# Batch 1 of additive-attention scores in pieces of 2048 rows, with one softmax behind the last piece

## What was changed

Batch 1 is computed as batch 0 is: 308 pieces of 2048 rows, tokens in natural order over three score banks. The 308 pieces of the last rows, their units, sums and tanhs are gone, and so are the mask and coefficient copies made for them. All of batch 1's softmax stands behind the last piece, with its products on GpSimd and one bias copy on ScalarE. The fourth weight job (quantise and transpose 128 rows of the feed-forward weights) moves from piece 125 (batch 0) to 268, later ones shift by some pieces: five jobs instead of six start in batch 0, ten instead of nine in batch 1. The plan is laid out with batch 0's durations throughout.

```diff
-    PIECES = 3 * STAGE
-    PER_B, LAST = STAGE, 2 * STAGE
-    WIDTH = (S, S - 512, 512)
+    PER_B, PIECES = STAGE, 2 * STAGE
...
-        JOB_AT = (50, 66, 100, 125, 268, 286, 396, 412, 428, 444, 460, 474, 488, 502, 516)
+        JOB_AT = (50, 66, 100, 268, 290, 390, 406, 422, 438, 454, 470, 486, 502, 518, 532)
...
-        MSTD_AT, SD_AT, SCOL_AT = 520, 536, LAST + 4
+        MSTD_AT, SD_AT, SCOL_AT = 520, 545, PIECES - 10
...
         def make_plan():
-            step, exp_e, clamp = (1.91, 1.49), (1.9, 1.5), (1.25, 1.0)
-            poly, recip, prod, pooled = (8.4, 6.5), (12.9, 9.75), (2.25, 1.75), (4.7, 3.6)
+            step, exp_e, clamp = 1.9, 1.9, 1.25
+            poly, recip, prod, pooled = 8.35, 12.87, 2.25, 4.65
...
             def x_recip(g):
-                d = poly[g % 2][:, 0:WIDTH[PHASE_OF[g] // EC]]
+                d = poly[g % 2]
...
+            pool.wait_ge(scol_ready, 1)
+            for c in range(Q4):
+                products, e3, cr = tail_products(c)
+                pool.wait_ge(exp_done, Q4 + c + 1)
+                if c >= 2:
+                    pool.wait_ge(soft_step, 3 * Q4 + c - 1)
+                nc.gpsimd.tensor_tensor(products, e3.unsqueeze(1).to_broadcast([P, 2, Q4, KG * 32]),
+                                        cr.unsqueeze(2).to_broadcast([P, 2, Q4, KG * 32]), ALU.mult)\
+                  .then_inc(prod_ready, 1)
...
-                    nc.scalar.activation(slot(a)[:, 0:WIDTH[bt]], feat[:, ph % 2, 0:WIDTH[bt]], ACT.Tanh,
+                    nc.scalar.activation(slot(a), feat[:, ph % 2, :], ACT.Tanh,
                                          bias=atxt[:, e, bt * T + t:bt * T + t + 1]).then_inc(tanh_done, 1)
-            for u, (first, n) in enumerate(UNITS):
-                at = (u + 1) % NSLOT * SLOT
-                unit = ring[:, at:at + n * 512]
-                act.wait_ge(sums_ready, first + n - LAST)
-                nc.scalar.activation(unit, unit, ACT.Tanh).then_inc(tanh_done, 1)
-                if u in EXP_AFTER:
-                    exp_scores(*EXP_AFTER[u])
-            act.wait_ge(shifted, Q4 * B + 1)
-            nc.scalar.activation(e_last, e_last, ACT.Exp).then_inc(exp_done, 1)
+            act.wait_ge(masks_step, MASK_STEPS)
+            act.wait_ge(scored, PIECES)
+            nc.scalar.activation(rho_sb[:, 1, :], bank(1), ACT.Identity, bias=negm[:, 1, 1:2]).then_inc(rho_copied, 1)
+            for c in range(Q4):
+                exp_scores(1, c)
...
+            def tail_den(c):
+                _, e3, _ = tail_products(c)
+                dve.wait_ge(exp_done, Q4 + c + 1)
+                v.tensor_reduce(den[:, BT:TILES].rearrange("p (r c) -> p r c", c=Q4)[:, :, c], e3, AX, ALU.add)
+
+            def tail_num(c):
+                products, _, _ = tail_products(c)
+                dve.wait_ge(prod_ready, c + 1)
+                v.tensor_reduce(num[:, :, BT:TILES].rearrange("p n (r c) -> p n r c", c=Q4)[:, :, :, c], products, AX, ALU.add)\
+                 .then_inc(soft_step, 1)
...
-                if p >= LAST:
-                    add_text(p)
...
-            dve.wait_ge(soft_step, 3 * Q4 * B)
-            link(weighted_mean(0, TILES - Q4))
-            soft_last()
-            dve.wait_ge(soft_step, 3 * Q4 * B + 3)
-            weighted_mean(TILES - Q4, TILES).then_inc(soft_done, 1)
+            dve.wait_ge(soft_step, 3 * Q4)
+            link(weighted_mean(0, BT))
+            dve.wait_ge(scored, PIECES)
+            for k in (0, 2):
+                v.tensor_scalar(rho_sb[:, k, :], bank(k), negm[:, k, 1:2], None, ALU.add).then_inc(rho_copied, 1)
+            for c in range(Q4):
+                soft_shift(1, c)
+                if c:
+                    tail_den(c - 1)
+                if c >= 2:
+                    tail_num(c - 2)
+            tail_den(Q4 - 1)
+            for c in (Q4 - 2, Q4 - 1):
+                tail_num(c)
+            dve.wait_ge(soft_step, 4 * Q4)
+            weighted_mean(BT, TILES).then_inc(soft_done, 1)
...
-            pe.wait_ge(shifted, Q4 * B)
-            transpose_last()
-
-            keep_warm(140)
+            pe.wait_ge(scol_ready, 1)
+            pe.wait_ge(wq_copied, NJOB)
+            pe.wait_ge(feat_ready, len(FEATS))
+            keep_warm(20)
+            pe.wait_ge(rho_copied, 2 * KG)
+            for c in range(Q4):
+                transpose_scores(1, c)
+            keep_warm(240)
```

More of the change, by code:

```diff
@@ L47, in flamingo_gated_block @@
     GROUPS = (3, 4, 4, 4, 4, 4, 4, 4)
+    MASK_STEPS = 1 + PHASES + sum(len(set(GROUPS[ph:ph + EC])) for ph in range(0, PHASES, EC))
     LIMIT = 10.5
@@ L114, in flamingo_gated_block @@
         wcb_bc = aux[:, 4736:4736 + 2 * EC * P].rearrange("p (c k m) -> p c k m", c=2, k=EC)
-        prod_last = aux[:, 6272:6272 + 2 * Q4 * JT * GB].rearrange("p (c t n) -> p c t n", c=2, t=Q4)
-        prod = aux[:, 6272:6272 + 2 * Q4 * KG * 32].rearrange("p (c t n) -> p c t n", c=2, t=Q4)
+        prods = [aux[:, at:at + 2 * Q4 * KG * 32].rearrange("p (c t n) -> p c t n", c=2, t=Q4) for at in (6272, 4096)]
         sd_bc = aux[:, 4096:4608].rearrange("p (k c) -> p k c", k=EC)
@@ L305, in flamingo_gated_block @@
         BEHIND = 12
[L307 to L319, removed]
         def slot(a):
@@ L341, in flamingo_gated_block @@
             turns = {3: (-17, -9, 16, 26), 4: (10, 22, 34, 52), 5: (20, 30, 40, 50)}.get(ph, (10, 20, 30, 40))
-            for part in range(Q4 if ph < EC + 2 else Q4 - 1):
+            for part in range(Q4):
                 if ph:
@@ L346, in flamingo_gated_block @@
                 FEATS.append((ph // EC, ph % EC, part, ph % 2, part * 512))
[L347 to L360, removed]
         def feats_for(ph):
-            return sum(bt * EC + e <= ph for bt, e, part, _, _ in FEATS[:-2])
+            return sum(bt * EC + e <= ph for bt, e, part, _, _ in FEATS)
         JOBS = [("gu", i) for i in range(IC)] + [("d", i) for i in range(EC)]
         NJOB = len(JOBS)
-        JOB_AT = (50, 66, 100, 125, 268, 286, 396, 412, 428, 444, 460, 474, 488, 502, 516)
+        JOB_AT = (50, 66, 100, 268, 290, 390, 406, 422, 438, 454, 470, 486, 502, 518, 532)
         QUANT_AT = {at + k: (job, k) for job, at in enumerate(JOB_AT) for k in range(4)}
@@ L404, in make_plan @@
                 starts.append(clock)
-                clock += exp_e[bt]
-                for t in tokens(ph):
+                clock += exp_e
+                for t in range(4 * GROUPS[ph], T):
                     if len(acts) >= EARLY:
-                        clock += step[bt]
+                        clock += step
                     acts.append((bt, clock, ("act", ph, t)))
@@ L420, in make_plan @@
                       (QUANT_AT, 0.95), (WCOPY_AT, 0.7), (RHO_AT, 0.7), (SHIFT_AT, 1.1), (SUMS_AT, 3.4))
-            chores = sorted((when(p), cost) for table, cost in tables for p in table if EARLY <= p < LAST)
+            chores = sorted((when(p), cost) for table, cost in tables for p in table if EARLY <= p < PIECES)
             def run(cost):
@@ L437, in make_plan @@
                     free = max(free, when(EXP_P[ph]) + 4.0)
-                ops.append((run(poly[bt] + (clamp[bt] if first else 0.0)), "poly", g))
-                if bt and ends[0] - recip[bt] - 1.0 < free < ends[0] + 3.5:
+                ops.append((run(poly + (clamp if first else 0.0)), "poly", g))
+                if bt and ends[0] - recip - 1.0 < free < ends[0] + 3.5:
                     while chores and chores[0][0] <= ends[0] + 3.5:
@@ L468, in flamingo_gated_block @@
         PLAN, X_OPS = make_plan()
-        assert len(PLAN) == LAST and all(k[0] == "act" for k in PLAN[:EARLY])
+        assert len(PLAN) == PIECES and all(k[0] == "act" for k in PLAN[:EARLY])
         ACT_NO, POS, FIRST_ACT, ACTS_TO = {}, {}, {}, [0] * (PHASES + 1)
@@ L506, in store_out, with tail_products @@
               .then_inc(out_stored[n % 3], 16)
+        def tail_products(c):
+            e3 = e_sb[:, c, :].rearrange("p (r t) -> p r t", r=Q4)
+            return prods[c % 2], e3, crow[:, :, 1, :]
         @block.sync
@@ L539, in _ @@
             weight_in(0)
-            for p in range(LAST):
+            for p in range(PIECES):
                 if p in STATS_AT:
@@ L638, in _ @@
                     n = min(32, T - 32 * k)
-                    pool.dma_start(maski[32 * part:32 * part + n, k, 0:1], q_mask[0:1, 32 * k:32 * k + n].rearrange("b g -> g b"),
+                    pool.dma_start(maski[32 * part:32 * part + n, k, :], q_mask[:, 32 * k:32 * k + n].rearrange("b g -> g b"),
                                    allow_slow_non_contiguous=True).then_inc(mask_in, 16)
[L641 to L648, removed]
             steps = [1]
@@ L707, in pooled_terms @@
                 ph = PHASE_OF[g]
-                width = WIDTH[ph // EC]
-                e = E_HOME[ph][:, 0:width]
+                e = E_HOME[ph]
                 pool.wait_ge(lead_ready, g + 1)
@@ L713, in pooled_terms @@
                 pool.wait_ge(poly_step, 4 * (g + 1) + 4)
```

(147 more changed lines are left out.)

119 lines of the change are left out of this document (18 added, 101 removed).

## What the kernel has to compute

```python
# x (2, 2048, 512), ctx (2, 77, 512); S = 2048 rows, T = 77 text tokens, D = 512
xn   = layernorm(x)
h    = tanh(ctx @ Ws [token t] + xn @ W [row s] + b)     # (batch, S, T, D)
rho  = h @ w ; masked ; att = softmax(rho, over the 77 tokens)
txt  = att @ ctx
ws, bs = tanh(txt . Wcw + bcw), tanh(txt . Wcb + bcb)    # one number for each row
x    = x + tanh(g_xattn) * (ws * xn + bs)
x    = x + tanh(g_ffn) * quantised_ffn(layernorm(x))     # 512 -> 1408 -> 512, scales over all of x
...
```

## Baseline

| | |
|---|---|
| median of three runs | 1323.65 us |
| profiled execution, and its span | 1323.92 us, 1322.1 us |
| busy: TensorE, VectorE, ScalarE, GpSimd | 1123.5, 1211.8, 1151.4, 316.1 us |
| `L835` tanh of 2048 and 1536 rows, x483 | 816.9 us |
| `L841` tanh of the last rows, 6144 elements at a time, x27 | 134.8 us |
| `L1074` sums for the last rows, x308 | 123.2 us |
| `L1100` reciprocals, x31 | 350.1 us |
| `L1540`, `L1505` score matmuls, without and with the last rows | 694.6, 91.5 us |
| granted TensorE clock, 546.6 to 935 us, 935 to 1070 us | 1.00, 0.87 |

### Profiler output for the unedited kernel

The page is one execution under the profiler, slowest core; times in us unless marked ns, Lnnn a source line. Parts: engine busy times, 40 slices in busy tenths (PEclk is TensorE's granted clock), DMA queues, the critical chain, the costliest instruction groups (busy, mean ns, idle before and its releaser), DMA issues. The chain is left out here.

```text
span 1322.1 us, 17460 instructions
## 1 busy us (share of the span) xinstructions
PE 1123.5 (85%) x7031; PEld 349.9 (26%) x7053; DVE 1211.8 (92%) x1307; ACT 1151.4 (87%) x768; POOL 316.1 (24%) x257
## 2 busy tenths in 40 slices
PE   7898689787867967799898898898667689999998
PEld 5321112121211211122121222122111164444443
DVE  7799999999999999998989999999999949888777
ACT  4999999999999986999999989999999965554695
POOL 7108952232222222042232222433000000000000
PEclk9999989899999999899999999999898899999999
DMA  7000001100001000000000101000000015732296
GB/s 233 1 17 1 32 25 56 56 25 0 25 26 31 17 17 17 1 0 1 17 16 20 36 27 40 0 1 4 22 1 1 1 41 159 198 81 81 70 357 218
DMA packets 45493, 65.15 MB, mean 49 GB/s; under 512 B 19387, under 2 KB 21451, under 8 KB 45413
## 3 DMA queue, kind: packets, MB, share of 16 engines
q1 hardware_dynamic: 44128, 63.72, 15.2%
q10 hardware_dynamic: 197, 0.32, 0.1%
q0 software_dynamic: 1088, 0.01, 0.1%
HBM read 46.20 MB, written 14.16 MB: 46 GB/s over the span
## 5 line engine op out<-in xcount | busy, mean ns | idle before, releaser
L835 ACT ACTIVATE big<-big,atxt 128x1536 f32<-128x1536 f32 (+1 forms) x483 | 816.9, 1774 | 45.5 <-PE ps L1540 44.7
L1540 PE MATMUL ps<-big,wslide 128*32 128x512 f32 x3448 | 529.2, 614 | 102.4 <-ACT big L835 97.1
L1100 DVE RECIPROCAL big<-big 128x1536 f32<-128x1536 f32 (+1 forms) x31 | 350.1, 11293 | 0.3
L1540 PEld LDWEIGHTS ps<-big,wslide 128*32 128x32 f32 x3448 | 97.7, 110 | 454.8 <-ACT big L835 347.4
L1540 PE MATMUL ps<-big,xflat 128*32 128x512 f32 x864 | 165.4, 631 | 30.5 <-DVE big L1100 20.2
L1673 PE MATMUL ps<-aux,wgu 128*128 128x512 bf16 x666 | 146.0, 379 | 0.7
L1444 PE MATMUL ps<-big,aux 128*128 128x512 f32 x256 | 142.3, 646 | 1.5 <-ACT big L746 1.2
L841 ACT ACTIVATE big<-big 128x6144 f32<-128x6144 f32 (+1 forms) x27 | 134.8, 5063 | 1.1 <-DVE big L1074 1.0
L1505 PE MATMUL ps<-big,wslide 128*32 128x512 f32 x616 | 91.5, 709 | 42.7 <-ACT big L841 42.7
L1074 DVE TENSOR_SCALAR big<-big,atxt 128x512 f32<-128x512 f32 x308 | 123.2, 485 | 3.9 <-PE ps L1540 2.5
L886 ACT ACTIVATE aux<-ps,xflat 128x512 f32<-128x512 f32 x88 | 60.3, 687 | 68.8 <-PE ps L1673 65.1
(11 more groups left out here) (215 smaller groups left out, 1057.0 us busy)
## 6 DMA issues: line engine op xcount, KB each, us to landing
aux<-in_x_dram SPq DMA_DIRECT2D x96, 256.0 KB, 2.8
out_dram<-aux SPq DMA_DIRECT2D x32, 256.0 KB, 3.5
hidden_spill<-big SPq DMA_DIRECT2D x6, 768.0 KB, 4.2
big<-hidden_spill SPq DMA_DIRECT2D x6, 768.0 KB, 6.9
wgu<-in_x_dram SPq DMA_DIRECT2D x11, 256.0 KB, 6.5
aux<-in_L_ffn_w_gate_dram SPq DMA_DIRECT2D x11, 256.0 KB, 2.6
aux<-in_L_ffn_w_up_dram SPq DMA_DIRECT2D x11, 256.0 KB, 2.9
aux<-in_L_ffn_w_down_dram SPq DMA_DIRECT2D x4, 704.0 KB, 4.0
```

The lines of the kernel that those rows point to most:

```text
L835: nc.scalar.activation(slot(a)[:, 0:WIDTH[bt]], feat[:, ph % 2, 0:WIDTH[bt]], ACT.Tanh, bias=atxt[:, e, bt * T + t:bt * T + t + 1]).then_i ...
L1100: v.reciprocal(d, d).then_inc(recip_ready, 1)
L1540: last = mm(bank(k)[32 * tile:32 * tile + 32, :], rows, piece[:, part * 512:(part + 1) * 512], start=opens, stop=True, skip_group_check=True)
```

## Expected

Behind the first stage the path was taken to run on ScalarE, with VectorE tight in batch 1. Sum: 1323.65 - 35 (last scores) + 8 (softmax) - 4 (moved job) = about 1293 us, range 1280 to 1308.

## On the chip

The kernel now needs 3.9% less time.

The changed kernel takes 1272.97 us, median of four runs (1271.29 to 1273.79), against 1323.7 us: a ratio of 0.9614 (95% interval 0.9597 to 0.963), 50.7 us less. The prediction had the direction and about three fifths of the size (30.7 us).

The account below looks back on a forecast made before the run.

Parts of the forecast that it names:

- The prediction's sum for the wide batch 1: Whole kernel without the moved job: last scores at about 1035 us instead of 1069.8 (-35), softmax +8 us.
- the job that leaves batch 0: End of batch 0, which waits on reciprocals: one weight job (estimated at 6.5 us) moved to batch 1 gives perhaps 4 us.
- The stage of batch 1: Batch 1 on ScalarE: last scores end near 546.6 + 472 + 15 + 2 = 1035 us instead of 1069.8.
- Two terms in that: ScalarE in batch 1: 472 us for 244 wide tanhs and exponentials; 15 us idle from late VectorE terms, plus 2.
- the 460 that the prediction expected: VectorE in batch 1: 366 us busy plus 90 us for wider groups and one weight job, some 460 of 472 us.
- The softmax behind the last piece: After the last scores: all 2048 rows queue on VectorE with GpSimd products between, 13 us where 512 rows took 5.5.
- The way to a slower kernel: Batch 1: VectorE delays drop TensorE to 1.2 GHz; half the batch costs 60 us or more, near 1350 us; slower 0.04.

## Review

### Why the prediction was right in direction and wrong in size

**Main cause.** The 50.7 us have two parts. With the wide batch 1 and everything else of the change, but the fifteen weight jobs at their old places, the kernel took 1296.8 us, 26.6 us below the 1323.4 us of the kernel before on the same chip. The new places of the weight jobs gave the other 23.8 us, down to 1273.0. The prediction's sum for the wide batch 1 (35 us less until the last scores, 8 us more in the softmax, together 27) matches the first part, in part by luck, as told below. The second part was forecast at 4 us, and this is the step that failed. The split depends on the order: in the kernel before, the new places alone gave 4.5 us, and the wide batch 1 then the other 46.

**Why the places are worth that much.** The prediction counted the job that leaves batch 0 as work, 4 us. It did not look at single durations in the two jobs that stand late in batch 0. In the kernel before, their scalings and roundings run while GpSimd makes its products and are held until a product ends: in the later job 3.15 us instead of 0.17, and 5.05 instead of 0.88. That is 13.6 us over the two jobs, on a VectorE that is 98% busy and whose reciprocals TensorE, and behind it ScalarE, wait for. In the changed kernel the two jobs late in batch 0 run clear of the products. With these scalings, roundings and conversions left out of the two jobs, everything else of the kernel before kept, it took 1306.0 us, 17.4 us less, which is the hold of 13.6 plus 3.8 us of their own work. So the hold was on the path for its full length. Of the 23.8 us, batch 0 shows 19.0 in the traces (VectorE's first copy of its scores at 525.0 us instead of 544.0): the hold's 13.6, and 5.4 for the job that left, close to the 4 forecast. The rest is in batch 1 and is told below.

The Trainium skill, "SBUF — State Buffer", section "Who interferes with whom", states that VectorE's `tensor_scalar` in its two-port mode and a GpSimd instruction exclude each other for a whole instruction, that a VectorE instruction with two SBUF inputs contends with GpSimd's reads, and that `tensor_reduce` on this chip never does. The traces agree: the held scaling of the kernel before ends at 508.67 us and the product at 508.65. In the changed kernel a difference of two inputs of 32 elements took 4.58 us at 864.77 beside a product, and the next operation, a sum of the same size, 0.20 us. A maximum of 1024 elements that begins inside a product of the kernel before (469.10 us) takes 1.21 us, as without one (1.20). A reciprocal of 2048 elements beside two products takes 12.93 us, as everywhere.

**The places alone were not enough.** Put into the kernel before by themselves, the new places brought VectorE to its first copy of batch 0's scores 15.2 us earlier, but the kernel took 1318.9 us, only 4.5 less. The narrow batch 1 lays neighbouring tokens over all three score banks, so none of its tokens but the first few could be scored before batch 0's third bank had been copied, and the order of VectorE now had a reciprocal of 9.74 us in front of that copy: TensorE idle for 9.17 us, ScalarE for 8.21. With the three copies in a row it took 1310.3 us. The changed kernel also has a reciprocal of 12.94 us in front of its third copy and loses nothing: with the copies in a row it took 1273.2 us against 1273.0. By its code, its tokens go through the banks in natural order and need only the first one for the first 32 tokens of a phase. The prediction passed over this: besides the width, the change took a barrier away. The barrier does not explain all. Without it the places gave 13.4 us in the kernel before, in the changed kernel 23.8, and where the other 10 us come from stays open.

**The stage of batch 1.** The forecast was 1035 us for the last scores with no gain in batch 0. With the old places VectorE began to copy them at 1035.6 us. Two terms in that were off and cancelled. From 546.6 us, where the sum started, ScalarE was busy for 464.1 us, not 472, mainly because three of the 244 tanhs already stood (5.7 us too much in the sum). It was idle for 24.9 us, not the 17 of the sum (15, and 2 behind the last tanh). With the new places the idle time of the stretch between the first copies of batch 0's and of the last scores is 17.9 us instead of 27.5. Why was not isolated. VectorE's busy time in this stretch of the changed kernel, 465.6 us, is near the 460 that the prediction expected, but also by luck: 26.5 us of it are waits for GpSimd's products, where the kernel before had 13.9. Part of ScalarE's idle time may come from them, since its two long waits, 5.94 us until 762.43 and 7.26 until 890.30, stand some 20 us behind held operations (9.40 us from 735.19, 3.52 and 4.58 us from 861.33). No run moved these jobs alone.

**Where the gain of the wide batch 1 comes from.** The last rows cost ScalarE 134.8 us in tanhs of their own, and made VectorE spend 123.2 us on sums that a wide tanh has for nothing in its bias. The groups now cover those rows too: 64 tokens of 512 rows leave ScalarE. That the groups' cover gives most was refuted. With twelve groups in batch 1 instead of sixteen, ScalarE has exactly the rows of before and the groups too, and the kernel still took 1284.9 us. The sixteen additional tanhs cost 29.3 us and 16.6 us of ScalarE's idle time vanished, so that the cover is worth 12 us net. The larger part of the difference between the first copies of batch 0's and of the last scores, 27.9 of 40.6 us, stays when the rows on ScalarE are those of before. It is idle time: 27.0 us before, in 24 waits for TensorE's score matmuls (23.4 us of it) and hardly any for the sums of the last rows (1.0 us), against 1.3 us with twelve groups. That the same groups spread over the whole stage do this is an argument and not shown, for the twelve-group kernel also has the new places and no held operation in this stretch.

**The softmax behind the last piece.** Forecast at 13 us in place of 5.5, measured at 13.0 (from the first copy at 1009.71 us to the gates at 1022.67). All that stands behind the last scores took 259.6 us instead of 252.1, 7.5 more. The timeline of the changed kernel has the alternation that was forecast, down to the last numerator waiting for GpSimd:

```profile
1019.32 1.81 POOL L680 TENSOR_TENSOR aux<-big,crow 128x768 f32<-128x768 f32 x1 [0.34 <-DVE soft L1093]
1019.55 0.94 DVE L1093 TENSOR_REDUCE soft<-aux 128x8 f32<-128x768 f32 x1
1021.17 0.95 DVE L1093 TENSOR_REDUCE soft<-aux 128x8 f32<-128x768 f32 x1 [0.67 <-POOL aux L680]
1022.15 0.25 DVE L1219 RECIPROCAL soft<-soft 128x16 f32<-128x16 f32 x1
```

**The way to a slower kernel** was TensorE's clock falling to its 1.2 GHz level through the middle stretch. The mean granted clock was 0.95 between the copies of batch 0's and of the last scores, and 0.96 before, so it did not come.

### What to carry to other kernels

Where an engine is full, read the longest single instruction of each small group beside its mean: one of 3.15 us among others of 0.17 is a wait in disguise, and moving it may pay more than removing its work. Before crediting a rewrite, put its change of schedule alone into the old kernel and take it alone out of the new one. The two answers can differ (4.5 and 23.8 us here), and the difference points at something that hides the gain: here a wait that gave 8.6 us when it was removed, and more that was not found. Then look for the same waits in the new kernel: this one still has 41.8 us of them in its two batches, on an engine that is 96% busy or more. What moving them would give was not tried.

### What the runs showed of the hardware

A VectorE operation on two elements a partition waited 3 us for a GpSimd product of 2048 elements to end, and a pair of 512-element roundings 4.2 us. So did a difference of two inputs of 32 elements (4.58 us instead of about 0.2). Reciprocals of 2 and of 2048 elements (0.16 and 12.93 us) and reductions of 384 to 1408 elements a row (1.21 us for two of 1024 to a partition) passed beside the same products at their usual length. So did a `tensor_scalar` that copied out of PSUM (0.68 us at 504.92 in the kernel before).
